# Selective scan by 512-column halves, with the output product shared between VectorE and GpSimd

### What does this kernel compute?

```python
def step(state, xs):
    d_t, B_t, C_t, u_t = xs
    dA = jnp.exp(d_t[..., None] * A)
    state = state * dA + (d_t * u_t)[..., None] * B_t[:, None, :]
    y_t = jnp.einsum('ben,bn->be', state, C_t)
    return (state, y_t)
y = jnp.moveaxis(ys, 0, -1)
y = y + D[None, :, None] * u
y = y * silu(z)
```

### What was edited?

Each unit's scan is split into two 512-column scans. That of the first tile writes H into a PSUM bank, and VectorE multiplies it by C into SBUF; that of the second writes H into SBUF, and GpSimd multiplies it by C, two units later, ahead of that unit's dB. The dA buffers become a ring of three 512-column PSUM banks, and the zero columns go, as each scan starts from its own initial value. TensorE adds the two products separately, GpSimd's one unit later. The semaphores follow; the cut parts rename them and drop the two fills of the zero columns.

```diff
@@ -231,17 +231,18 @@
         xdbl, positive = sb("xdbl", [W, L]), sb("positive", [P, EB, L])
         u, delta, du = ([sb(f"{n}{i}", [P, EB, L]) for i in range(2)] for n in ("u", "delta", "du"))
-        NH = 3
-        dB, H = ([sb(f"{n}{i}", [P, EH, L]) for i in range(r)] for n, r in (("dB", 2), ("H", NH)))
+        NH, NA = 3, 3
+        dB = [sb(f"dB{i}", [P, EH, L]) for i in range(2)]
+        H = sb("H", [P, 2 * NH, L])
+        HD, HP = ([H[:, i * NH + r, :] for r in range(NH)] for i in range(2))
         NS = 4
         BC = [sb(f"BC{i}", [P, 2, L]) for i in range(NS)]
 
-        in_rows = H[0][:].rearrange("p e (h c) -> p (e h) c", c=C)
-        x_rows, dt_rows = H[1][0:W, 0, :], dB[0][:, 0, 0:EB * R].rearrange("p (e r) -> p e r", e=EB)
+        in_rows = H[:, 0:EH, :].rearrange("p e (h c) -> p (e h) c", c=C)
+        x_rows, dt_rows = H[0:W, EH, :], dB[0][:, 0, 0:EB * R].rearrange("p (e r) -> p e r", e=EB)
         norm = Norm(chip, name + "_norm", st)
         ps_y, ps_w = chip.ps(name + "_y", [P, EH, L], F32, st), chip.ps(name + "_w", [P, 2, L], F32, st)
-        dA = [chip.ps(f"{name}_dA{i}", [P, EH, L], F32, st) for i in range(2)]
-        flat = "p e t -> p (e t)"
+        dA, ps_H = chip.ps(name + "_dA", [P, NA, L], F32, st), chip.ps(name + "_H_bank", [P, L], F32, st)
 
         def gate(b):
...
@@ -306,7 +308,8 @@
                     n, s = b * NU + k, k % N
                     if n >= NS:
-                        sp.wait_ge(s_hc, n - NS + 1)
+                        sp.wait_ge(s_hd, n - NS + 1)
+                        sp.wait_ge(s_hp, n - NS + 1)
                     sp.dma_start(BC[n % NS][:], bc_dram[b].rearrange("(w n) t -> n w t", w=2)[s:s + 1].broadcast_to(
                         [P, 2, L])).then_inc(s_bc[n % NS], 16)
...
@@ -373,6 +376,16 @@
                 m.then_inc(s_y0, 1)
 
+            def add_dve(n):
+                pe.wait_ge(s_hd, n + 1)
+                pe.matmul(ps_y[:, 0, :], ident[:], HD[n % NH], start=False, stop=True,
+                          skip_group_check=True).then_inc(s_ad, 1)
+
+            def add_pool(n):
+                pe.wait_ge(s_hp, n + 1)
+                pe.matmul(ps_y[:, 1, :], ident[:], HP[n % NH], start=False, stop=True,
+                          skip_group_check=True).then_inc(s_ap, 1)
+
             for item in ITEMS[:3 * EB + 1]:
                 work(*item)
...
@@ -380,13 +393,12 @@
                     for item in AT[b, k]:
                         work(*item)
+                    if n:
+                        add_pool(n - 1)
                     if k % N == 0:
                         y_start(b, k // N)
-                    pe.wait_ge(s_hc, n + 1)
-                    for j in range(EH):
-                        m = pe.matmul(ps_y[:, j, :], ident[:], H[n % NH][:, j, :], start=False, stop=True,
-                                      skip_group_check=True)
-                    m.then_inc(s_acc, 1)
+                    add_dve(n)
+            add_pool(B * NU - 1)
             for item in ITEMS[-TB:]:
                 work(*item)
...
@@ -475,12 +487,11 @@
                         if k == LOG:
                             log_part(b + 1)
-                    n = b * NU + k
-                    if n >= 2:
-                        act.wait_ge(s_sc, n - 1)
                     for j in range(EH):
-                        e = k // N * EH + j
-                        act.activation(dA[n % 2][:, j, 1:], delta[b % 2][:, e, 1:], ACT.Exp,
+                        i, e = 2 * (b * NU + k) + j, k // N * EH + j
+                        if i >= NA:
+                            act.wait_ge(s_sc, i - NA + 1)
+                        act.activation(dA[:, i % NA, :], delta[b % 2][:, e, :], ACT.Exp,
                                        scale=a_neg[:, e, k % N:k % N + 1]).then_inc(s_dA, 1)
 
...
@@ -489,6 +500,10 @@
                 pool.wait_ge(s_err, b + 1)
                 pool.tensor_tensor(delta[b % 2][:], delta[b % 2][:], du[b % 2][:], ALU.add).then_inc(s_log, 1)
+
+            def product(n):
+                pool.wait_ge(s_sc, 2 * n + 2)
+                pool.tensor_tensor(HP[n % NH], HP[n % NH], BC[n % NS][:, 1, :], ALU.mult).then_inc(s_hp, 1)
 
             add_error(0)
...
@@ -497,12 +512,16 @@
                             add_error(b + 1)
                     n, h = b * NU + k, k // N
+                    if n >= 2:
+                        product(n - 2)
                     pool.wait_ge(s_du, b + 1)
                     pool.wait_ge(s_bc[n % NS], 16 * (n // NS + 1))
                     if n >= 2:
-                        pool.wait_ge(s_hc, n - 1)
+                        pool.wait_ge(s_sc, 2 * (n - 1))
                     pool.tensor_tensor(dB[n % 2][:], du[b % 2][:, h * EH:(h + 1) * EH, :],
                                        BC[n % NS][:, 0:1, :].broadcast_to([P, EH, L]), ALU.mult).then_inc(s_dB, 1)
+            for n in range(B * NU - 2, B * NU):
+                product(n)
 
         @block.vector
...
@@ -536,7 +553,8 @@
 
             def gated(b, h):
-                dve.wait_ge(s_acc, (2 * b + h + 1) * N)
+                dve.wait_ge(s_ad, (2 * b + h + 1) * N)
+                dve.wait_ge(s_ap, (2 * b + h + 1) * N)
                 dve.wait_ge(s_z, b + 1)
                 at = gate(b)[:, h * EH:(h + 1) * EH, :]
...
@@ -563,16 +581,22 @@
                             softplus(b + 1)
                     n = b * NU + k
-                    dve.wait_ge(s_dA, (n + 1) * EH)
                     dve.wait_ge(s_dB, n + 1)
+                    dve.wait_ge(s_dA, 2 * n + 1)
+                    if n:
+                        dve.wait_ge(s_hd, n)
+                    dve.tensor_tensor_scan(ps_H[:], dA[:, 2 * n % NA, :], dB[n % 2][:, 0, :], 0.0,
+                                           ALU.mult, ALU.add).then_inc(s_sc, 1)
+                    dve.wait_ge(s_dA, 2 * n + 2)
                     if n >= NH:
-                        dve.wait_ge(s_acc, n - NH + 1)
-                    dve.tensor_tensor_scan(H[n % NH][:].rearrange(flat), dA[n % 2][:].rearrange(flat),
-                                           dB[n % 2][:].rearrange(flat), 0.0, ALU.mult, ALU.add).then_inc(s_sc, 1)
-                    dve.wait_ge(s_sc, n + 1)
+                        dve.wait_ge(s_ap, n - NH + 1)
+                    dve.tensor_tensor_scan(HP[n % NH], dA[:, (2 * n + 1) % NA, :], dB[n % 2][:, 1, :], 0.0,
+                                           ALU.mult, ALU.add).then_inc(s_sc, 1)
+                    dve.wait_ge(s_sc, 2 * n + 1)
                     dve.wait_ge(s_bc[n % NS], 16 * (n // NS + 1))
-                    dve.tensor_tensor(H[n % NH][:], H[n % NH][:], BC[n % NS][:, 1:2, :].broadcast_to([P, EH, L]),
-                                      ALU.mult).then_inc(s_hc, 1)
+                    if n >= NH:
+                        dve.wait_ge(s_ad, n - NH + 1)
+                    dve.tensor_tensor(HD[n % NH], ps_H[:], BC[n % NS][:, 1, :], ALU.mult).then_inc(s_hd, 1)
             gated(B - 1, 1)
             for t in range(TB):
                 add_y(B - 1, t)
```

More of the change, by code:

```diff
@@ L256, in stage_mamba @@
         s_bc = [sem(f"bc_loaded{i}") for i in range(NS)]
-        s_dA, s_dB, s_sc, s_hc, s_acc = sem("dA"), sem("dB"), sem("scanned"), sem("hc"), sem("accumulated")
+        s_dA, s_dB, s_sc = sem("dA"), sem("dB"), sem("scanned")
+        s_hd, s_hp, s_ad, s_ap = sem("product_dve"), sem("product_pool"), sem("added_dve"), sem("added_pool")
         s_z, s_y0, s_yz, s_yt, s_add = sem("gate"), sem("y_start"), sem("gated"), sem("y_transposed"), sem("added")
@@ L324, in _ @@
             pe.wait_ge(s_skip, EB + EB * TAPS)
-            pe.wait_ge(s_pad, 4)
+            pe.wait_ge(s_pad, 2)
             def free_bank(n):
@@ L400, in _ @@
             act.copy(dt_T[:], ps_y[0:R, 1, :]).then_inc(s_wc, 1)
-            act.wait_ge(s_pad, 4)
+            act.wait_ge(s_pad, 2)
             def copy_in(b, e):
@@ L518, in _ @@
                                   ALU.mult).then_inc(s_skip, 1)
-            for i in range(2):
-                dve.memset(dA[i][:, :, 0:1], 0.0).then_inc(s_pad, 1)
-            dve.wait_ge(s_pad, 4)
+            dve.wait_ge(s_pad, 2)
             norm.moments(dve)
```

### What does the profiler show before the change?

The page is one execution under the profiler, slowest core; times in us unless marked ns, Lnnn a source line. Parts: engine busy times, 40 slices in busy tenths (PEclk is TensorE's granted clock), DMA queues, the critical chain, the costliest instruction groups (busy, mean ns, idle before and its releaser), DMA issues. The chain is left out here.

```text
span 4455.4 us, 45280 instructions
## 1 busy us (share of the span) xinstructions
PE 3589.7 (81%) x15168; PEld 1712.3 (38%) x15168; DVE 3101.8 (70%) x3845; ACT 1754.5 (39%) x2929; POOL 1264.7 (28%) x838
## 2 busy tenths in 40 slices
PE   5677547999999999667999789755877766689698
PEld 2233224555555555321333344332332222244354
DVE  4999998677877764546886366354658999944464
ACT  4555322222222211333777243354646444321154
POOL 2666634111222110360000100026425666500122
PEclk8999888999999999886999889876998999989899
DMA  3444431133222212256662200010004444411520
GB/s 107 122 131 132 124 94 34 49 96 96 80 73 76 79 61 77 82 124 75 69 73 31 102 5 0 3 59 10 0 6 115 124 124 124 119 45 39 101 43 30
DMA packets 241360, 326.91 MB, mean 73 GB/s; under 512 B 40036, under 2 KB 141158, under 8 KB 240088
## 3 DMA queue, kind: packets, MB, share of 16 engines
q1 hardware_dynamic: 241160, 324.37, 29.6%
HBM read 276.33 MB, written 47.98 MB: 73 GB/s over the span
## 5 line engine op out<-in xcount | busy, mean ns | idle before, releaser
L387 PE MATMUL m_y<-m_H,ident 128*128 128x512 f32 x1024 | 529.9, 646 | 325.9 <-DVE m_H L574 325.8
L504 POOL TENSOR_TENSOR m_dB<-m_du,m_BC 128x1024 f32<-128x1024 f32 x256 | 617.6, 2413 | 393.0 <-DVE m_H L574 376.4
L570 DVE TENSOR_TENSOR_SCAN m_H<-m_dA,m_dB 128x1024 f32<-128x1024 f32 x256 | 583.1, 2278 | 13.0 <-ACT m_dA L483 7.9
L483 ACT ACTIVATE m_dA<-m_delta,m_a_neg 128x511 f32<-128x511 f32 x512 | 331.7, 682 | 484.9 <-DVE m_H L570 484.0
L387 PEld LDWEIGHTS m_y<-m_H,ident 128*128 128x128 f32 x1024 | 189.3, 201 | 641.2 <-DVE m_H L574 463.2
L1587 DVE TENSOR_REDUCE a_core_minus_max<-a_core_a 128x1 f32<-128x512 f32 x512 | 317.1, 683 | 110.5 <-PE a_core_a L1413 110.5
L574 DVE TENSOR_TENSOR m_H<-m_H,m_BC 128x1024 f32<-128x1024 f32 x256 | 356.0, 1391 | 8.8
L1539 ACT ACTIVATE X<-a_core_s 128x512 f32<-128x512 f32 x512 | 264.5, 604 | 114.1 <-PE a_core_s L1413 114.1
L999 POOL TENSOR_TENSOR ctxT<-ctxT,f_scales 128x1024 f32<-128x1024 f32 x48 | 104.2, 2171 | 538.3 <-DVE ctxT L824 538.3
L1065 DVE SCALAR_TENSOR_TENSOR XN<-f_u,f_power_back,XN 128x512 f32<-128x512 f32 x128 | 95.8, 748 | 227.1 <-PE f_u L896 227.1
L1413 PE MATMUL a_core_a<-a_core_k,a_core_q 96*128 96x512 bf16 x512 | 209.4, 412 | 54.3 <-DMA a_core_v<-a_v 41.5
(11 more groups left out here) (391 smaller groups left out, 7260.6 us busy)
## 6 DMA issues: line engine op xcount, KB each, us to landing
m_BC<-bc_rows SPq DMA_DIRECT2D x256, 512.0 KB, 4.8
XN<-in_L_ffn_w_dram SPq DMA_DIRECT2D x72, 256.0 KB, 2.7
ternary<-ctxT SPq DMA_DIRECT2D x96, 128.0 KB, 1.7
a_core_q<-a_q_parts SPq DMA_DIRECT2D x48, 256.0 KB, 18.7
a_core_k<-a_k_parts SPq DMA_DIRECT2D x48, 256.0 KB, 19.5
f_w_tern<-ternary SPq DMA_DIRECT2D x24, 512.0 KB, 6.6
f_core_q<-f_q_parts SPq DMA_DIRECT2D x24, 512.0 KB, 10.9
XN<-in_L_ffn_w_gate_dram SPq DMA_DIRECT2D x24, 256.0 KB, 2.7
```

The lines of the kernel that those rows point to most:

```text
L387: m = pe.matmul(ps_y[:, j, :], ident[:], H[n % NH][:, j, :], start=False, stop=True, skip_group_check=True)
L483: act.activation(dA[n % 2][:, j, 1:], delta[b % 2][:, e, 1:], ACT.Exp, scale=a_neg[:, e, k % N:k % N + 1]).then_inc(s_dA, 1)
L504: pool.tensor_tensor(dB[n % 2][:], du[b % 2][:, h * EH:(h + 1) * EH, :], BC[n % NS][:, 0:1, :].broadcast_to([P, EH, L]), ALU.mult).then_in ...
L570: dve.tensor_tensor_scan(H[n % NH][:].rearrange(flat), dA[n % 2][:].rearrange(flat), dB[n % 2][:].rearrange(flat), 0.0, ALU.mult, ALU.add) ...
```

### How fast was the old version?

| | |
|---|---|
| time, median of 3 runs | 4458.69 us (4457.68 to 4460.87) |
| profiled execution: time, span | 4457.19 us, 4455.4 us |
| VectorE busy over the span | 3101.8 us (70%) |
| GpSimd busy over the span | 1264.7 us (28%) |
| ScalarE busy over the span | 1754.5 us (39%) |
| TensorE matmul busy over the span | 3589.7 us (81%) |
| scan loop of L0, 88 to 612 us: VectorE, GpSimd, ScalarE, TensorE busy of 524 us | 512.39, 319.87, 235.14, 363.89 us |

### What did the forecast say?

VectorE paced the scan loop, GpSimd would after the change. Units were to win 0 to 15 us and work between them to fall from some 17 to 13 to 15 us in eight batches, together about 28 us: 4431 us, within 4392 to 4482.

### What happened to the run time?

New time over old: 0.9875, so faster.

The changed kernel takes 4402.58 us (median of 4 runs, 4399.01 to 4408.29) against 4458.3 us (median of 4 runs): a ratio of 0.9875, 95% interval 0.9858 to 0.9892, so 56 us faster. The forecast was 4431 us, 27 us faster. The profiled span went from 4455.4 to 4397.7 us, 57.7 us less, and all of it lies in the two scan stages: from a stage's first scan to its last residual addition L0 fell from 526.65 to 497.18 us and L3 from 525.89 to 497.19 us.

What follows compares the result with a forecast made beforehand.

Steps and rivals of the forecast that it cites:

- the pace-setter: Scan loop: with a 512-column product added, GpSimd needs 3.55 to 3.65 us a unit, almost where VectorE was.
- 3.05 us for VectorE: Scan loop: VectorE's unit with two 512-column scans and one 512-column product from PSUM, 0.57 us less than before.
- the term for work between the units: Between units of the scan loop: some 17 us a batch become 13 to 15 us, in eight batches.
- The wait on the two dB buffers: Between units, after the change: two to three us of waiting, counted against the gain.
- The prediction's 4.49 us for that addition: Between units: GpSimd's own addition comes onto the path after the change, at 4.49 us.
- about 8 us for VectorE's passes that shut GpSimd out: Between units: VectorE passes with both inputs in SBUF shut GpSimd out while they run, about 8 us more.
- The term for the units: The 256 units of the scan loop alone: only 0 to 15 us won, as GpSimd becomes the pace-setter.
- 1.2 to 1.3 us for GpSimd's 512 columns: GpSimd's new product in each unit: its cost, taken from 2.36 us for 1024 columns and 4.49 us for 2048.
- this exclusion for the large softplus passes: VectorE passes with both inputs in SBUF: 2.29 us alone, 4.31 us in the median beside GpSimd.

### Why the gain was twice the forecast

The forecast was 4431 us, and the kernel took 4402.58 us, within the range of 4392 to 4482 us but with 56 us of gain where 27 us were forecast. The direction and the engine that sets the pace were right: the forecast let GpSimd become the pace-setter at 3.55 to 3.65 us a unit, and it did, at 3.53 us, with 3.05 us for VectorE as forecast. The sizes were not: of the forecast's 28 us some 20, by the middle of its ranges, stood for work between the units and the rest for the units, and the traces show about 39 and 18 us.

**The step that failed is the term for work between the units.** The prediction put it at some 17 us a batch before and 13 to 15 us after, as VectorE's passes would fall only partly into its slack and GpSimd would lose two to three us waiting on the two dB buffers. (The terms that it names for after, 4.49, about 8 and two to three us, add up to 14.5 to 15.5 us.) Measured, from one batch's first softplus pass to the next's and less 32 units, it was 18.3 us (133.5 - 32 x 3.60) and is 12.8 us (125.75 - 32 x 3.53). Two parts were wrong:

- VectorE's gating and residual additions now cost nothing inside the loop. Cutting them from the changed kernel left the loop of L0, from its first unit's start to its last's, at 487.42 us against 487.37 us; cutting them from the kernel before took 10.6 us off it (516.28 to 505.67 us).
- The wait on the two dB buffers isn't there. GpSimd's own addition (4.51 us), its wait for VectorE's pass ahead of it (3.56 us) and its two lengthened passes (2.05 and 2.03 us) make 12.2 of the 12.8 us. The prediction's 4.49 us for that addition and about 8 us for VectorE's passes that shut GpSimd out were about right; after each stall VectorE, which needs 3.05 us a unit, makes up the time.

**The term for the units was mis-sized too.** It was 0 to 15 us, though the prediction's own figures (3.62 us before, 3.55 to 3.65 us after) reach from 8 us lost to 18 us won; a unit went from 3.60 to 3.53 us, 18 us in all. The forecast took 1.2 to 1.3 us for GpSimd's 512 columns and 2.36 us for dB; in the trace the two take 1.26 and 2.35 us, and by their records each starts some 0.04 us before the one ahead of it has ended.

**Main cause.** VectorE, which set the pace of the scan loop, was relieved until GpSimd set it, and what VectorE does between the units moved into its slack, all but the softplus passes: what a stage's loop holds beyond its units fell from 59.1 to 39.1 us in L0, and in both stages by 39 of the 57.7 us of span. The gating and residual additions are 21 of the 39 (10.6 us a stage before, none after), as the runs without them show; the other 18 are put down to softplus passes that hold the loop up less and to late decay factors that are made up for. These were seen in the timeline alone, and no run takes them apart. That GpSimd paces is shown by halving its product: the unit fell from 3.53 to 3.05 us, and the kernel took 4346.26 us.

**What the prediction did not see is how VectorE was relieved.** Keeping the split and the PSUM bank but all products on VectorE gave 4421.91 us, 35 us of the gain; GpSimd's share of the product adds the other 19 to 20. The 35 are mostly no saving of work: in the kernel before, VectorE's product, with both inputs in SBUF, waited in 202 of the 256 units for the end of a GpSimd pass, nearly always dB, and ended 1.08 us behind it. Shortening dB alone, with the scan and product of the kernel before, brought the unit from 3.60 to 3.46 us and the kernel to 4415.31 us, 43 us less; 28.8 us of that lie in the product and 13 us in two softplus passes that waited for dB too. The prediction reckoned with this exclusion for the large softplus passes and not for the product, whose mean of 1.39 us it took as its cost; undisturbed it takes 1.23 us. In the changed kernel VectorE's product reads one input from PSUM and takes 0.67 us while GpSimd works all the time.

The Trainium skill states the rule in "SBUF — State Buffer", section "Who interferes with whom": a VectorE instruction with two SBUF inputs contends with a GpSimd instruction that reads SBUF, and the contention is an exclusive lock. The trace agrees: a product of the kernel before that began 0.30 us before dB's end ended 1.08 us behind it, and so did one that began 2.41 us before the end of GpSimd's addition.

The two ways to count the gain, by runs (35 and 19 to 20 us) and by the timeline (18 us in the units, 39 us beyond them), do not match term by term: the kernel with all products on VectorE has the better unit (3.43 us) and the worse time beyond the units (63.4 us), the changed kernel the reverse (3.53 and 39.1 us). The former's unit is 0.17 us shorter than the 3.60 us before. Which part of this the split gives apart from the PSUM input was not tried; as halving dB alone gives 0.14 us, some 0.03 us would be left for it.

### What carries over to other kernels?

Before moving work to a slower engine, look at whether the fast engine's mean is its undisturbed time: here some 0.14 us of VectorE's product was, in most units, waiting for another engine's pass, and an input in PSUM or a shorter pass ended it. When a second engine takes over the pace, price each pass of the first engine again by whether it has slack now, since passes that lengthened the loop before can then cost nothing (here 10.6 us a stage before and none after). The split itself is to be weighed too: with GpSimd at 3.53 us and VectorE at 3.05 us a unit, GpSimd had the larger share.

### What did the runs show of the hardware?

A VectorE pass that waits for GpSimd can be passed over more than once. The 2048-column pass begun at 173.33 us in the changed kernel took 5.27 us, where its like takes 1.22 us undisturbed: it found GpSimd in one dB, and GpSimd's product and next dB, queued back to back, both went first; it ended at 178.60 us, 1.09 us behind the second (177.51). The six passes of this kind inside the loops took 5.26 to 5.28 us each.

A scan's time hardly depended on where its result goes or on GpSimd beside it: 1.23 us for 512 columns into PSUM and 1.20 us into SBUF, followed by the next start after 1.14 and 1.12 us, with one input from PSUM and one from SBUF. In the run with GpSimd's product halved the scans into PSUM took 1.22 to 1.23 us both where GpSimd was idle throughout (12 scans) and where it worked throughout (225).
